# Two layer normalisations of a scan moved from VectorE to ACT, with shifts made by GpSimd

### What is the reference?

```python
x = L0_attn_u                       # 2048 tokens x 256
xn = _layernorm(x, axis=-1)         # the first norm
x = x + _L0_attn_ref(xn, ...) + _L0_ffn_ref(xn, ...)
xn = _layernorm(x, axis=-1)         # the second norm
x = x + _L1_attn_ref(xn, ...) + _L1_ffn_ref(xn, ...)
return x
```

### Which lines change?

The second norm of chunk c-2 and the first norms of blocks 2 and 3 are computed by ACT as `x * rstd + shift`. GpSimd makes `shift = -mean * rstd`, for the second norm with one more instruction per chunk, for the first with two instructions in chunk 1. ACT applies the second norm ahead of its evictions of place 2, and the first norm at the end of the second chunk of a block. The first norms of blocks 0 and 1 stay on VectorE.

```diff
--- before.py
+++ after.py
@@ -321,6 +321,7 @@
 
         stats, mv, rstd = sb("stats", [P, NT, 6]), sb("mv", [P, NT, 2]), sb("rstd", [P, NT])
         stats2, mv2, var2, rstd2 = sb("stats2", [P, 6]), sb("mv2", [P, NC, 2]), sb("var2", [P, NC]), sb("rstd2", [P, NC])
+        shift1, shift2 = sb("shift1", [P, NT]), sb("shift2", [P, NC])
         neg_half, eps = sb("neg_half", [P, NT]), sb("eps", [P, NT])
         xn = s.xn
         xn2, xn2T_hi, xn2T_lo = sb("xn2", [P, D]), sb("xn2T_hi", [P, KD * P], F32R), sb("xn2T_lo", [P, KD * P], F32R)
@@ -527,8 +528,10 @@
 
                 pool.wait_ge(ln_step, 2 * c + 2)
                 nc.gpsimd.tensor_tensor(var2[:, c:c + 1], mv2[:, c, 1:2], eps[:, 0:1], ALU.add).then_inc(pow2_step, 1)
-                pool.wait_ge(pow2_step, c + 1)
-                nc.gpsimd.tensor_tensor(rstd2[:, c:c + 1], var2[:, c:c + 1], neg_half[:, 0:1], ALU.pow).then_inc(rstd2_ready, 1)
+                pool.wait_ge(pow2_step, 2 * c + 1)
+                nc.gpsimd.tensor_tensor(rstd2[:, c:c + 1], var2[:, c:c + 1], neg_half[:, 0:1], ALU.pow).then_inc(pow2_step, 1)
+                pool.wait_ge(pow2_step, 2 * c + 2)
+                nc.gpsimd.tensor_scalar(shift2[:, c:c + 1], mv2[:, c, 0:1], -1.0, rstd2[:, c:c + 1], ALU.mult, ALU.mult).then_inc(rstd2_ready, 1)
 
             def key_rotated(b):
 
@@ -557,6 +560,10 @@
                     second_scale(c - 2)
                 if c == 1:
                     first_scale(slice(2 * CH, NT), 7, 4)
+                    pool.wait_ge(rstd_first, 6)
+                    nc.gpsimd.tensor_tensor(shift1[:, 2 * CH:NT], mv[:, 2 * CH:NT, 0], rstd[:, 2 * CH:NT], ALU.mult).then_inc(rstd_first, 1)
+                    pool.wait_ge(rstd_first, 7)
+                    nc.gpsimd.tensor_scalar(shift1[:, 2 * CH:NT], shift1[:, 2 * CH:NT], -1.0, None, ALU.mult).then_inc(rstd_first, 1)
                 if c + 1 < NC:
                     weigh(c + 1)
                 if j == 1 and b < NB:
@@ -689,6 +696,20 @@
                 act.wait_ge(ytr_mm, c + 1)
                 wait(act, out_mm, c)
                 nc.scalar.activation(yT_hi[:].rearrange("p k l -> p (k l)"), psum[:, B_YO, :], ACT.Copy).then_inc(y_hi, 1)
+
+            def first_norm(b):
+
+                act.wait_ge(ring_mm, SLOT["tr", b - 1, HALVES - 1] + 1)
+                act.wait_ge(rstd_first, 8)
+                for j in range(CH):
+                    t = b * CH + j
+                    nc.scalar.activation(xn[:, j, :], x[:, t, :], ACT.Identity, bias=shift1[:, t:t + 1], scale=rstd[:, t:t + 1]).then_inc(xn_ready, 1)
+
+            def second_norm(c):
+
+                wait(act, ring_mm, SLOT["tr2", c - 1, 0] + 1 if c else 0)
+                act.wait_ge(rstd2_ready, c + 1)
+                nc.scalar.activation(xn2[:], x[:, c, :], ACT.Identity, bias=shift2[:, c:c + 1], scale=rstd2[:, c:c + 1]).then_inc(xn2_ready, 1)
 
             def square_sum(c):
                 act.wait_ge(y_ready, c + 1)
@@ -759,6 +780,8 @@
                     query_high()
                 if c == 0:
                     dt_exponential(1)
+                if 0 <= c - 2 < NC:
+                    second_norm(c - 2)
                 taken(slots(c, 2))
                 if tr2_ahead(c):
                     second_high(c - 2)
@@ -769,6 +792,8 @@
                 if c < NC:
                     square_sum(c)
                 taken(slots(c, 3))
+                if j == 1 and b + 1 < NB:
+                    first_norm(b + 1)
                 if c == NC:
                     key_high(NB - 2)
                 if j == CH - 2 and b == NB - 1:
@@ -811,8 +836,6 @@
             def first_norm(b):
 
                 wait(dve, ring_mm, SLOT["tr", b - 1, HALVES - 1] + 1 if b else 0)
-                if b == 2:
-                    dve.wait_ge(rstd_first, 6)
                 for j in range(CH):
                     t = b * CH + j
                     nc.vector.tensor_scalar(xn[:, j, :], x[:, t, :], mv[:, t, 0:1], rstd[:, t:t + 1], ALU.subtract, ALU.mult).then_inc(xn_ready, 1)
@@ -971,12 +994,6 @@
                 dve.wait_ge(ln_step, 2 * c + 1)
                 step_over(dve, dve_passed)
                 nc.vector.bn_aggr(mv2[:, c, :], stats2[:]).then_inc(ln_step, 1)
-
-            def second_norm(c):
-
-                wait(dve, ring_mm, SLOT["tr2", c - 1, 0] + 1 if c else 0)
-                dve.wait_ge(rstd2_ready, c + 1)
-                nc.vector.tensor_scalar(xn2[:], x[:, c, :], mv2[:, c, 0:1], rstd2[:, c:c + 1], ALU.subtract, ALU.mult).then_inc(xn2_ready, 1)
 
             def second_low(c):
                 dve.wait_ge(xn2_hi, c + 1)
@@ -1107,8 +1124,6 @@
                     half = (c - NC) // 2
                     dve.wait_ge(own_mm, half + 1)
                     nc.vector.tensor_copy(s.x_own[:, half, :], psum[:, OWN_BANKS[half], 0:D]).then_inc(own_out, 1)
-                if 0 <= c - 2 < NC:
-                    second_norm(c - 2)
                 fills(c, 2)
                 if ahead and j == 0:
                     convolve(b, [0, 1])
@@ -1116,7 +1131,6 @@
                     cum_lines(b)
                     convolve(b, [2, 3] if beyond else [2, 3, 4])
                 if beyond and j == 2:
-                    first_norm(b + 1)
                     convolve(b, [4])
                     if tr2_ahead(c):
                         second_low(c - 2)
```

### What does the profiler show before the change?

One profiled execution on the slowest core, in us unless ns is written; L12 is line 12 of the kernel. 1 busy time (PEld: TensorE's weight loads), 2 busy tenths in 40 slices (PEclk: granted clock), 3 DMA queues, 4 the chain that ended last, 5 costly groups with the idle time before them and its releaser, 6 DMA issues. The chain is left out here.

```text
span 492.4 us, 9094 instructions; the slowest of 8 cores (487.0 to 492.4 us)
## 1 busy us (share of the span) xinstructions
PE 443.0 (90%) x3184; PEld 321.6 (65%) x3184; DVE 339.1 (69%) x721; ACT 249.3 (51%) x588; POOL 216.2 (44%) x253
## 2 busy tenths in 40 slices
PE   5898869699899789996968989989999999999996
PEld 2756656476677566774756667765677767676774
DVE  2795868987788867889567754456766665757533
ACT  2247535359356573651755433215545555656653
POOL 5230513664347625563467756123413444445430
PEclk9799979979999989998979988989999999999999
DMA  8900000000000000000000000031202222322100
GB/s 220 296 24 13 2 0 1 1 1 1 0 2 2 0 1 0 3 0 1 0 2 1 2 0 1 0 116 36 65 2 65 65 73 60 97 65 65 34 3 21
DMA packets 7790, 16.54 MB, mean 34 GB/s; under 512 B 1217, under 2 KB 4162, under 8 KB 7618
## 3 DMA queue, kind: packets, MB, share of 16 engines
q1 hardware_dynamic: 7600, 15.93, 10.7%
q10 hardware_dynamic: 146, 0.03, 0.1%
HBM read 15.70 MB, written 0.26 MB: 32 GB/s over the span
## 5 line engine op out<-in xcount | busy, mean ns | idle before, releaser
L1917 DVE TENSOR_REDUCE part_max<-psum 128x1 f32<-128x512 f32 (+1 forms) x80 | 49.2, 633 | 30.1 <-PE psum L1645 23.0
L1807 ACT ACTIVATE probs<-psum 128x512 f32<-128x512 f32 (+1 forms) x80 | 44.3, 554 | 47.5 <-PE psum L1670 27.4
L515 POOL TENSOR_TENSOR yv<-yv,scan 128x512 f32<-128x512 f32 x16 | 20.4, 1276 | 108.8 <-DVE scan L946 108.8
L1580 POOL TENSOR_TENSOR ex_lo<-ex_raw,ex_hi 128x768 fp32r<-128x768 f32 x22 | 41.1, 1868 | 46.9 <-ACT ex_hi L1779 46.9
L846 DVE SCALAR_TENSOR_TENSOR conv<-pre,small,conv 128x512 f32<-128x512 f32 x60 | 49.2, 877 | 0.2
L691 ACT ACTIVATE yT_hi<-psum 128x512 fp32r<-128x512 f32 x16 | 9.5, 595 | 60.2 <-PE psum L1289 60.2
L102 PE MATMUL psum<-stage 128*128 128x512 f32 (+1 forms) x80 | 36.0, 451 | 3.5 <-DVE stage L822 3.1
L1279 PEld LDWEIGHTS psum<-scan 128*128 128x128 f32 x256 | 33.4, 204 | 8.2 <-issue 8.2
L1684 PE MATMUL psum<-probs,values 128*32 128x128 f32 (+3 forms) x768 | 35.0, 256 | 0.0
L505 POOL TENSOR_TENSOR scan<-scan,decay 128x512 f32<-128x512 f32 x16 | 23.5, 1469 | 22.9 <-DVE scan L927 22.9
L1597 POOL TENSOR_TENSOR h_lo<-gated,h_hi 128x256 fp32r<-128x256 f32 x22 | 16.2, 736 | 38.2 <-ACT h_hi L1855 38.2
(11 more groups left out here) (297 smaller groups left out, 1349.3 us busy)
## 6 DMA issues: line engine op xcount, KB each, us to landing
ex_raw<-in_experts SPq DMA_DIRECT2D x22, 384.0 KB, 3.2
scan<-in_factors SPq DMA_DIRECT2D x1, 2048.0 KB, 16.1
x<-in_u SPq DMA_DIRECT2D x3, 512.0 KB, 18.6
xc<-in_w_xbc SPq DMA_DIRECT2D x1, 640.0 KB, 8.7
zs<-in_w_zdt SPq DMA_DIRECT2D x1, 520.0 KB, 7.3
x<-in_u SPq DMA_DIRECT2D x2, 256.0 KB, 3.8
k_parts<-in_w_out SPq DMA_DIRECT2D x1, 512.0 KB, 19.5
k_parts<-in_w_own SPq DMA_DIRECT2D x1, 274.0 KB, 5.9
```

The lines of the kernel that those rows point to most:

```text
L515: nc.gpsimd.tensor_tensor(yv[:, c % 2, :], yv[:, c % 2, :], xd[c % 2], ALU.add).then_inc(y_step, 1)
L1580: nc.gpsimd.tensor_tensor(w_lo[:, e % WRING, :], w_raw[:, e % RAWS, :], w_hi[:, e % WRING, :].bitcast(F32), ALU.subtract).then_inc(w_lo_re ...
L1807: nc.scalar.activation(probs[:, n % PRING, 0:w], psum[:, B_S + n % 2, 0:w], ACT.Exp, scale=float(DH) ** -0.5).then_inc(prob_ready, 1)
L1917: nc.vector.tensor_reduce(part_max[:, p % 2, sp % SPH, first // BANK:first // BANK + 1], psum[:, MAX_BANKS[u], 0:w], AX, ALU.max).then_inc ...
```

### What were the times without the change?

| what | value |
|---|---|
| median of 3 runs | 493.93 us (492.67 to 494.63) |
| the profiled execution's own time | 494.07 us |
| its span, slowest core | 492.4 us |
| TensorE busy | 443.0 us, 90% |
| VectorE busy | 339.1 us, 69% |
| ACT busy | 249.3 us, 51% |
| GpSimd busy | 216.2 us, 44% |
| from 100 to 260 us, of 160 us: TensorE, VectorE | 141.8 us, 125.2 us |
| the same: ACT, GpSimd | 92.5 us, 81.8 us |
| VectorE idle just before the 16 second norms, ended by GpSimd's power | 8.5 us, 8 times |
| one convolution tap on VectorE, 128x512, mean | 877 ns |
| one copy of 256 columns on ACT | about 0.4 us |

### What did the forecast say?

VectorE was taken as nearest to its limit in the scan's chunk loop. Savings of 1.5 us a block, 6 us in four, less the serial chain and GpSimd's extra steps, left 4.5 us: 489.5 us, between 483.5 and 496.5 us.

### Did it help?

New time over old: 1.0085, so slower.

The kernel became slower: 497.98 us (median of 20 runs) against 493.25 us of the kernel before (20 runs), a ratio of 1.0085 with a 95% interval of 1.0063 to 1.0107. 489.5 us was forecast.

What follows compares the result with a forecast made beforehand.

Steps and rivals of the forecast that it cites:

- 25.5 us could go at most: Chunk loop of the scan: VectorE's norms and its waits for GpSimd's power, 25.5 us if all lay on the path.
- In the first chunk of a block: Evictions start 1.1 us later as ACT waits for GpSimd; VectorE waits for the second group's eviction: 0, perhaps 0.4 us lost.
- its lead: VectorE is 2.35 us ahead in the first chunk of a block and gives this back while waiting for an eviction.
- In the second chunk: Second chunk of a block: ACT is late and does not wait, the taps have their inputs; the 1.14 us norm is saved.
- GpSimd's extra steps in chunk 1: GpSimd's added instructions in chunk 1 were to cost some tenths of a us.
- In the third chunk: Third chunk of a block: VectorE sheds 1.30 + 1.05 us and about 1.7 us of first norms; about 0.5 us comes out.
- the ring: TensorE's ring, which needs ACT's evictions; claimed to be 1.9 us later in the third chunk of a block.
- In the fourth chunk: Fourth chunk of a block, where VectorE waits on TensorE and ACT as well: 0.2 us saved.
- The serial chain behind the scan: Behind the scan's last chunks, where VectorE idles, the shift lengthens a serial chain by 0.3 us three times.
- The strongest way to the other side: ACT's wait delays first- and third-chunk evictions 1 to 2 us each, TensorE pays in full: 499 us; slower by over 0.5%: 0.19.

Runs made afterwards that it cites:

- a third kernel: The changed kernel with only the first norms of blocks 2 and 3 put back on VectorE: 494.8 us, ratio 1.0035 to the kernel before.

### Why was the prediction wrong?

The kernel took 497.98 us where 489.5 us was forecast. The main cause of the measured loss is long stretches at TensorE's lower clock, 1.2 GHz, on one to a few cores of nearly every run: the slowest core lost 4.5 us (491.1 to 495.6 us) and the median core 0.5 us. In the profiled execution the three slow cores ran at that level for some 17 us, beginning in chunk 3, the last chunk of a block, where TensorE stands idle until ACT evicts the key and value rows. With seven useless matmuls put there and all of the change kept, the slowest core came back to 490.7 us and the ratio to before to 1.0010. With the second norm back on VectorE, the first norms on ACT and extra matmuls in chunks 3 and 7 the slowest core went from 495.7 to 487.0 us and the median one stayed at 485. Under it lies a second cause that every core pays: ACT made the second norm ahead of an eviction for which TensorE waits. With that eviction ahead of the norm the ratio fell to 0.9951 and the median core to 484.3 us, and no core of 72 was slow.

Step by step, with chunks counted from 0 and timed from GpSimd's first gating instruction of a chunk to that of the next, on core 5 where no other core is named:

- *VectorE is the engine nearest to its limit in the chunk loop; 25.5 us could go at most, and most of it won't.* The caution held, the premise did not. From 100 to 260 us TensorE was busy 141.8 us in the kernel before and VectorE 125.2 us. VectorE gave up 18.5 us of work, and its waits for GpSimd's power, 8.5 us, went to ACT nearly whole (8.3 us in seven waits on core 6); the median core gained nothing.
- *In the first chunk of a block the evictions come 1.1 us later, VectorE gives its lead back, 0 to 0.4 us lost.* Right: VectorE waited 2.73 us for the second group's eviction in chunk 8, and the chunk took 14.4 us, 14.2 before. The evictions came 1.0 us later: ACT waited 0.48 us, and its next instruction began 0.51 us behind the norm's start. The norm itself took 0.60 us on ACT, not 0.4. The Trainium skill, "ScalarE: Activation LUTs", section "What ACT_TABLE_LOAD costs", says that each scale or bias read per partition adds about 93 ns to an activation; the trace agrees: 0.40 us for the copy of 256 columns with neither, 0.60 us for the norm with both.
- *In the second chunk 1.14 us are saved.* Mis-sized: chunk 5 saved 0.5 us and chunk 9 0.3 us.
- *GpSimd's extra steps in chunk 1 cost some tenths.* Wrong in sign: chunk 1 fell from 17.9 to 16.0 us. With both norms on VectorE and only GpSimd's two small instructions added it fell to 16.0 us too, so they are the reason. GpSimd's long instructions begin later, when VectorE's pair on 128x128 is through, which then takes 0.35 us each, not 1.16 and 3.42 us; the convolution taps behind it give half of the gain back. The Trainium skill, "SBUF — State Buffer", section "SBUF: two separate sides", says that GpSimd shares a pair of ports with such VectorE instructions as use both of VectorE's ports or read two inputs from SBUF, and that the pair is locked for a whole instruction, so that the loser blocks; the rows of 1.16 and 3.42 us agree, as they end within 0.1 us of an end on GpSimd.
- *In the third chunk the ring is 1.9 us later, and still 0.5 us comes out.* This step failed in direction where it matters: chunk 6 took 18.5 us, 16.1 before, while chunks 2 and 10 were 0.8 and 0.4 us shorter. The delay was priced by what VectorE would lose from its lead, while TensorE itself stopped: 2.98 us until ACT, held 2.15 us by GpSimd's power and shift, had emptied the bank. With the eviction ahead of the norm TensorE waited 0.24 us for it and 1.93 us for a later one, and the chunk took 16.3 us on six cores.
- *In the fourth chunk 0.2 us is saved.* This failed in size and in kind, and it is the step that moved the time most. Chunk 3 took 18.3 us on an ordinary core and 21.7 us on a slow one, 16.6 before. The sum had no term for the granted clock, and reckoned for one core where the metric takes the slowest of eight.
- *The serial chain behind the scan costs 0.3 us three times.* No such cost is seen: chunks 12 to 14 take 31.0 us after and 31.2 us before, and from the last chunk's gating to the end core 1 takes 195.4 us after and 195.3 us before.
- *The strongest way to the other side: ACT's wait holds up evictions in the first and third chunks, 499 us.* Its mechanism is what chunk 6 shows. That its time is near the measured 498 us is luck: the first chunks lost at most 0.2 us, and with the extra matmuls in chunk 3 the same mechanism leaves the slowest core at 490.7 us.

One danger that did not come about: ACT's new function might have needed its own table. The Trainium skill, "ScalarE: Activation LUTs", section "Table sets: the hidden batching unit", says that identity is in every set. The trace agrees: eight table loads of 1283 ns in the chunk loop before, eight after.

Left open is which idle time brings the lower clock, and why it lasts some 3.5 us on one core and 14 to 17 us on another. The longer wait in chunk 3 (0.8 us before, 1.6 us after) is not by itself the reason. With both norms on VectorE and GpSimd's two small instructions added, four cores of eight had the short stretch there at a wait of 0.8 us; with only the second norm on ACT, core 4 waited 1.4 us and had none. With the eviction ahead of the norm TensorE waits 1.1 us in chunk 3, as with the second norm back on VectorE; the first had no slow core in 72, the second 9 in 48 (mean clock below 0.942). What is shown is that filling the idle time takes the stretch in that chunk away.

### What carries over to other kernels?

Before an in-order engine is given new work, ask which of its later instructions frees a buffer for someone else, and what the new work waits for: put it behind the release, not ahead of it. Here the place of one norm, ahead of one eviction or behind it, made the difference between 0.9% slower and 0.5% faster. Where the time is that of the slowest core, compare the median core and the slowest one with their clocks before looking for a cause: they can have different ones.

### What did the runs show of the hardware?

- Two kernels alike up to 116 us: TensorE busy 2.44 us of the next 4, and the clock is 0.57 in the 4 us behind; busy 3.94 us, and it stays 1.00. In a third kernel it was busy 2.56 us of 4 in the same chunk, and the clock stayed 1.00. The stretch at 1.2 GHz lasted some 3.5 us on one core and some 17 us on another with the same program, with TensorE busy all through the long one.
- Useless matmuls in idle time made a kernel faster by 1.4% (ratios 1.0079 and 0.9936 to the kernel before), nearly all of it on the slowest core.
- A VectorE instruction on 128x128 took 3.42 us, not 0.35, beside four GpSimd instructions without a gap, and ended with the last of them. Some 0.6 us of delay on GpSimd took this away: chunk 1 was 1.9 us or more shorter on every core and the median core 1.8 us (488.7 to 486.9 us), while the kernel's time stayed (ratio 0.9998).
